# A last stage reordered, with the softmax exponentials taken head by head on ScalarE

### What does this kernel compute?

```python
x = x + conv_gated_block(layernorm(x))                # 1: in_proj, grouped conv, gate, small MLP, out_proj
# 2: cross attention, 8 heads, 64 keys per batch
scores = where(mask, q @ k.T / 8, -1e30)
x = x + (softmax(scores) @ v) @ Wo + bo               # rows with no valid key: zero before Wo
# 3: top-1 mixture, 8 experts that share one matrix, capacity 512 rows per expert
h = layernorm(x)
probs = softmax(h @ Wg); best = argmax(probs)
location = cumsum(one_hot(best)) - 1                  # running count over all 4096 rows
x = x + (location < 512 ? probs[best] : 0) * (h @ We + be)
```

### Which lines change?

In the attention part the scores are formed negated, VectorE takes the minimum for each head, GpSimd no longer subtracts it, and ScalarE takes eight exponentials with `scale=-1`, the minimum as bias and the sum accumulated, in place of one exponential and a sum on VectorE. In the mixture part the counting matmuls and all that hangs on them move one step later (`Y_AT` = 8), the addition to `seen` goes from VectorE to GpSimd, and `gf` and `gk` become `tensor_scalar`. The order within `step` changes on all five engines, and the tail has one step more. Declarations are left out.

```diff
@@ -1096,10 +1096,10 @@
         bias = cb_("bias", [P, 2, HEADS, KEYS])
         sc = cb_("sc", [P, 2, HEADS, KEYS])
         ex = cb_("ex", [P, 4, HEADS, KEYS])
-        mx, su, ri, rw = (cb_("mx", [P, 2, HEADS]), cb_("su", [P, HEADS]), cb_("ri", [P, HEADS]),
+        mx, su, ri, rw = (cb_("mx", [P, 2, HEADS]), cb_("su", [P, 2, HEADS]), cb_("ri", [P, HEADS]),
                           cb_("rw", [P, 2, HEADS]))
         lm, nl, eqp, pm = cb_("lm", [P, 1]), cb_("nl", [P, 1]), cb_("eqp", [P, E]), cb_("pm", [P, 1])
...
+        oh, seen = cb_("oh", [P, 2, E], BF16), cb_("seen", [P, E], BF16)
         e8, den, rden = cb_("e8", [P, E]), cb_("den", [P, 1]), cb_("rden", [P, 1])
...
 
-        LN2_AT, T2_AT, S_AT, PV_AT, WE_AT = 2, 3, 4, 6, 7
-        STEPS_TAIL = WE_AT
+        LN2_AT, T2_AT, S_AT, PV_AT, WE_AT, Y_AT = 2, 3, 4, 6, 7, 8
+        STEPS_TAIL = Y_AT
 
         def real(j):
...
@@ -1170,16 +1168,14 @@
             sp.dma_start(we_raw[:, :, :], We.rearrange(kn, p=P)).then_inc(w_landed["we"], 16)
 
             def step(b, k, j):
+                y = j(Y_AT)
+                if real(y):
+                    sp.wait_ge(yb_done, y + 1)
+                    sp.dma_start(out_v[(b - 1) * BSUBS + k], xr[:, k, :]).then_inc(out_stored[k], 16)
                 if not isinstance(b, int):
                     sp.wait_ge(out_stored[k], 16 * b)
                     sp.dma_start(xr[:, k, :], x1_dram[b * HALVES + k // SUBS, :, k % SUBS, :])\
                       .then_inc(x1_landed[k], 16)
-                y = j(WE_AT)
-                if real(y):
-                    sp.wait_ge(yb_done, y + 1)
-                    slot = (k - WE_AT) % RING
-                    yb = b if k >= WE_AT else b - 1
-                    sp.dma_start(out_v[yb * BSUBS + slot], xr[:, slot, :]).then_inc(out_stored[slot], 16)
 
 
             steps(sp, step, lambda sp: sp.wait_ge(x1_stored, 16 * TILES))
...
@@ -1211,10 +1207,6 @@
                     pe.wait_ge(xn2_done, t - AHEAD + 1)
                     at_least(pe, t2_lo, t - AHEAD)
                     transpose4(T2_B, xn2[:, (k - T2_AT) % 2, :], t2_tr)
-                if real(w):
-                    pe.wait_ge(xn3_done, w + 1)
-                    at_least(pe, t3_lo, w)
-                    transpose4(T3_B, xn3[:, (k - WE_AT) % 2, :], t3_tr)
                 if real(s):
                     sb_ = b if k >= S_AT else b - 1
                     if isinstance(b, int) and s == 0:
@@ -1227,6 +1219,16 @@
                         rows = xT[:, :, :, s * P:(s + 1) * P]
                     at_least(pe, sc_done, s)
                     product3(pe, S_B[:, :], pairs(rows, batch_of(m_w, sb_), KD)).then_inc(s_done, 1)
+                if real(w):
+                    pe.wait_ge(xn3_done, w + 1)
+                    at_least(pe, t3_lo, w)
+                    transpose4(T3_B, xn3[:, (k - WE_AT) % 2, :], t3_tr)
+                if real(y):
+                    pe.wait_ge(oh_done, y + 1)
+                    pe.wait_ge(seen_done, y + 1)
+                    pe.matmul(LOC_B[:, 0:E], tri[:, :], oh[:, (k - Y_AT) % 2, :], start=True, stop=False)
+                    pe.matmul(LOC_B[:, 0:E], ones_b[:, :], seen[:, :], start=False, stop=True)\
+                      .then_inc(loc_done, 1)
                 if real(p):
                     pb_ = b if k >= PV_AT else b - 1
                     if isinstance(b, int) and p == 0:
...
                     product3(pe, WE_B[:, :], pairs(x3, we_w, KD)).then_inc(we_done, 1)
-                    pe.wait_ge(oh_done, w + 1)
-                    at_least(pe, kept_done, w)
-                    pe.wait_ge(seen_done, w + 1)
-
-                    pe.matmul(LOC_B[:, 0:E], tri[:, :], oh[:, :], start=True, stop=False)
-                    pe.matmul(LOC_B[:, 0:E], ones_b[:, :], seen[:, :], start=False, stop=True)\
-                      .then_inc(loc_done, 1)
 
             def all_loaded(pe):
                 pe.wait_ge(m_landed[1], 16 * (B - 1))
@@ -1289,12 +1284,14 @@
                 if fresh(l):
                     normalise(l - AHEAD, k % 2, xr[:, (k - LN2_AT) % RING, :], xn2, rs2, nb2, nb2_done, t2_tr, xn2_done)
                 if real(s):
-                    act.wait_ge(sub_done, s + 1)
+                    q = (k - S_AT) % 2
+                    act.wait_ge(mx_done, s + 1)
                     at_least(act, pt_tr, s - 3)
-                    act.activation(ex[:, (k - S_AT) % 4, :, :], sc[:, (k - S_AT) % 2, :, :], ACT.Exp)\
-                       .then_inc(ex_done, 1)
-                if real(p):
-                    normalise(p, k % 2, xr[:, (k - PV_AT) % RING, :], xn3, rs3, nb3, nb3_done, t3_tr, xn3_done)
+                    at_least(act, ri_done, s - 1)
+                    for h in range(HEADS):
+                        e = act.activation(ex[:, (k - S_AT) % 4, h, :], sc[:, q, h, :], ACT.Exp, scale=-1.0,
+                                           bias=mx[:, q, h:h + 1], accum_out=su[:, q, h:h + 1])
+                    e.then_inc(ex_done, 1)
                 if real(w):
                     act.wait_ge(r_done, w + 1)
                     act.wait_ge(nl_done, w + 1)
@@ -1302,6 +1299,8 @@
                     at_least(act, rden_done, w)
                     act.activation(e8[:, :], R_B[:, 0:E], ACT.Exp, bias=nl[:, :], scale=S_SCALE,
                                    accum_out=den[:, :]).then_inc(den_done, 1)
+                if real(p):
+                    normalise(p, k % 2, xr[:, (k - PV_AT) % RING, :], xn3, rs3, nb3, nb3_done, t3_tr, xn3_done)
                 if isinstance(b, int) and s == 2:
                     split_weights()
 
...
                                        hbias[:, tb_, :].rearrange("p (h n) -> p h n", h=HEADS),
                                        maskb[:, t, :].unsqueeze(1).to_broadcast([P, HEADS, KEYS]), ALU.add)\
                         .then_inc(bias_done, 1)
-                if real(s):
-                    q = (k - S_AT) % 2
-                    pool.wait_ge(mx_done, s + 1)
-                    pool.tensor_tensor(sc[:, q, :, :], sc[:, q, :, :],
-                                       mx[:, q, :].unsqueeze(2).to_broadcast([P, HEADS, KEYS]),
-                                       ALU.subtract).then_inc(sub_done, 1)
+                if fresh(l):
+                    factors(l - AHEAD, k % 2, va2, nm2, rs2, nb2, va2_done, nm2_done, rs2_done, xn2_done, nb2_done)
+                if real(l):
+                    if fresh(l):
+                        pool.wait_ge(xn2_done, l - AHEAD + 1)
+                    else:
+                        pool.wait_ge(xn_done, TILES * SUBS + l + 1)
+                    r = xr[:, (k - LN2_AT) % RING, :]
+                    pool.tensor_tensor(r, r, bo_row[:, :], ALU.add).then_inc(bo_done, 1)
+                if real(y):
+                    pool.wait_ge(gk_done, y + 1)
+                    pool.wait_ge(seen_done, y + 1)
+                    pool.tensor_tensor(gbe[:, :], be_row[:, :], gf[:, :].to_broadcast([P, D]), ALU.mult)\
+                        .then_inc(gbe_done, 1)
+                    pool.wait_ge(gbe_done, y + 1)
+                    pool.wait_ge(y_done, y + 1)
+                    r = xr[:, k, :]
+                    pool.tensor_tensor(r, r, gbe[:, :], ALU.add).then_inc(yb_done, 1)
+                    pool.wait_ge(loc_done, y + 1)
+                    pool.tensor_tensor(seen[:, :], seen[:, :], oh[:, (k - Y_AT) % 2, :], ALU.add).then_inc(seen_done, 1)
                 if real(p):
                     factors(p, k % 2, va3, nm3, rs3, nb3, va3_done, nm3_done, rs3_done, xn3_done, nb3_done)
                 if real(s):
@@ -1344,25 +1355,8 @@
                     pool.tensor_tensor(ex[:, q, :, :], ex[:, q, :, :],
                                        rw[:, (k - S_AT) % 2, :].unsqueeze(2).to_broadcast([P, HEADS, KEYS]),
                                        ALU.mult).then_inc(pr_done, 1)
-                if real(l):
-                    if fresh(l):
-                        pool.wait_ge(xn2_done, l - AHEAD + 1)
-                    else:
-                        pool.wait_ge(xn_done, TILES * SUBS + l + 1)
-                    r = xr[:, (k - LN2_AT) % RING, :]
-                    pool.tensor_tensor(r, r, bo_row[:, :], ALU.add).then_inc(bo_done, 1)
-                if real(w):
-                    if isinstance(b, int) and w == 0:
-                        pool.wait_ge(w_landed["be"], 16)
-                    pool.wait_ge(gk_done, w + 1)
-                    at_least(pool, yb_done, w)
-                    pool.tensor_tensor(gbe[:, :], be_row[:, :], gf[:, :].to_broadcast([P, D]), ALU.mult)\
-                        .then_inc(gbe_done, 1)
-                    pool.wait_ge(gbe_done, w + 1)
-                    pool.wait_ge(y_done, w + 1)
-                    r = xr[:, (k - WE_AT) % RING, :]
-                    pool.tensor_tensor(r, r, gbe[:, :], ALU.add).then_inc(yb_done, 1)
-
+
+            pool.wait_ge(w_landed["be"], 16)
             pool.wait_ge(c_mask, 1)
             pool.wait_ge(landed["small"], 16 * SMALL)
```

(90 more changed lines are left out.)

### Where does the old version spend its time?

The page is one execution under the profiler, slowest core; times in us unless marked ns, Lnnn a source line. Parts: engine busy times, 40 slices in busy tenths (PEclk is TensorE's granted clock), DMA queues, the critical chain, the costliest instruction groups (busy, mean ns, idle before and its releaser), DMA issues.

```text
span 1416.1 us, 20388 instructions
## 1 busy us (share of the span) xinstructions
PE 1324.4 (94%) x7112; PEld 688.7 (49%) x7112; DVE 896.7 (63%) x2075; ACT 473.1 (33%) x895; POOL 517.8 (37%) x509
## 2 busy tenths in 40 slices
PE   7889999999999999999999999999969888878896
PEld 5335544554554554554454455455424434434443
DVE  5866743852753773564484275285359989989995
ACT  1554431431422432342243143143223323323331
POOL 1003420430440331241143044033067767767773
PEclk9999999999999999999999999999999999999999
DMA  8770001001000100100100100103221111111100
GB/s 285 227 264 31 1 1 60 1 0 60 1 1 24 37 1 1 61 1 0 60 1 0 60 1 1 60 1 149 89 97 46 45 46 45 45 45 45 45 25 36
DMA packets 33288, 70.79 MB, mean 50 GB/s; under 512 B 4016, under 2 KB 12976, under 8 KB 30256
## 3 DMA queue, kind: packets, MB, share of 16 engines
q1 hardware_dynamic: 33200, 69.65, 14.0%
HBM read 44.48 MB, written 25.17 MB: 49 GB/s over the span
## 4 chain that ended last, share of the span: by engine, by line
PE 64%; DVE 25%; issue 4%; DMA 3%; ACT 2%; POOL 1%; SPq 1%; DVEq 0%; POOLq 0%; ACTq 0%
PE bank L67 20%; PE bank L69 20%; PE bank L68 20%; DVE bn L1386 3%; DVE gk L1477 2%; DVE seen L1472 2%; DVE xs L1435 2%; DVE prT L1398 1%; DVE xs L1482 1%; DVE sc L1423 1%; DVE su L1455 1%; DVE x3T L1398 1%; DMA vw_scratch<-xT 1%; DVE x2T L1398 1%; PE bank L172 1%
## 5 line engine op out<-in xcount | busy, mean ns | idle before, releaser
L67 PE MATMUL bank<-xT,in_w 128*128 128x512 f16 x512 | 194.0, 379 | 1.7 <-DVE xT L209 1.7
L69 PE MATMUL bank<-xT,in_w 128*128 128x512 f16 x512 | 194.0, 379 | 0.0
L68 PE MATMUL bank<-xT,in_w 128*128 128x512 f16 x512 | 194.0, 379 | 0.0
L1051 POOL TENSOR_TENSOR hsum<-hsum,hh 128x512 f32<-128x512 f32 x56 | 71.3, 1273 | 208.9 <-DVE hh L950 208.9
L1046 POOL TENSOR_TENSOR hsum<-zero,hh 128x512 f32<-128x512 f32 x8 | 10.2, 1274 | 354.5 <-DVE hh L950 354.5
L1272 ACT ACTIVATE xn<-xs,nb,rs 128x512 f32<-128x512 f32 x60 | 48.9, 814 | 190.6 <-POOL nb L1319 190.5
L954 DVE SCALAR_TENSOR_TENSOR hT<-hh,hT 128x512 f16<-128x512 f32 x64 | 77.4, 1209 | 44.5 <-ACT hT L876 44.5
L67 PE MATMUL bank<-hT,conv_fc_w 128*128 128x512 f16 x256 | 97.0, 379 | 0.0
L68 PE MATMUL bank<-hT,conv_fc_w 128*128 128x512 f16 x256 | 97.0, 379 | 0.0
L69 PE MATMUL bank<-hT,conv_fc_w 128*128 128x512 f16 x256 | 97.0, 379 | 0.0
L67 PE MATMUL bank<-out_w,hT 128*128 128x512 f16 x256 | 97.0, 379 | 0.0
(11 more groups left out here) (233 smaller groups left out, 3227.9 us busy)
## 6 DMA issues: line engine op xcount, KB each, us to landing
xs<-in_x_dram SPq DMA_DIRECT2D x8, 1024.0 KB, 5.2
x_scratch<-xs SPq DMA_DIRECT2D x8, 1024.0 KB, 3.9
out_dram<-xs SPq DMA_DIRECT2D x32, 256.0 KB, 2.0
xs<-x_scratch SPq DMA_DIRECT2D x24, 256.0 KB, 3.1
m_scratch<-raw SPq DMA_DIRECT2D x16, 256.0 KB, 2.8
vw_scratch<-xT SPq DMA_DIRECT2D x16, 256.0 KB, 3.8
in_w<-m_scratch SPq DMA_DIRECT2D x4, 1024.0 KB, 7.0
conv_fc_w<-vw_scratch SPq DMA_DIRECT2D x4, 1024.0 KB, 7.0
```

The costliest lines, as they stand in the source:

```text
L67: pe.matmul(out, l_hi, r_hi, start=start and n == 0, stop=False)
L68: pe.matmul(out, l_hi, r_lo, start=False, stop=False)
L69: mm = pe.matmul(out, l_lo, r_hi, start=False, stop=stop and n == last)
L1051: pool.tensor_tensor(hsum[:, :], hsum[:, :], hh[:, g % 2, :], ALU.add).then_inc(h_sum, 1)
```

### How long did it take before?

| what | value |
|---|---|
| median of 3 runs | 1415.03 us |
| span of the profiled execution | 1416.1 us |
| busy over the span: PE, DVE, ACT, POOL | 1324.4, 896.7, 473.1, 517.8 us |
| DVE busy in the last ten of 40 slices, tenths | 5 9 9 8 9 9 8 9 9 5 |
| PE busy in the same slices | 9 6 9 8 8 8 7 8 8 6 |
| POOL busy in the same slices | 3 3 0 6 7 7 6 7 7 6 |
| ACT ACTIVATION_READ_ACCUMULATOR after the router's exponential | 0.19 us |

### What happened to the run time?

The changed kernel took 1375.63 us in the median of 4 runs (1374.86 to 1379.42), the kernel before 1414.32 us on the same chip (1411.09 to 1417.3).

The account below looks back on a forecast made before the run. VectorE paced the last stage at 11.33 us a step; afterwards a ring through in-order queues would hold it at about 10.3. 1415 - 30 + 2 = 1387 us, 8 times in 10 between 1370 and 1401.

Parts of the forecast that it names:

- VectorE sets the pace, and 2.7 us of 11.33 can be taken from it: Last stage: VectorE, busy 94.12 of 100 us, loses exponentials' sum 0.68, running count 1.00 and most of gate product's 1.15.
- A ring through the engines' queues: Last stage: chain between low parts of probabilities, VectorE 7.7 us, factors 0.75, normalisation 0.8, high part 0.6, handovers: about 10.3.
- TensorE's own work: Last stage: TensorE's step without its waits of 1.08 and 0.66 us, about 9.6 us; not expected to be reached.
- About 30 steps of that gain: Last stage: each step falls by 1.0 us, over some 30 steps 30 us.
- The tail term: End of the last stage: one extra step gives back 1 to 2 us.
- Eight exponentials of 0.35 to 0.45 us each, off the path: Last stage, ScalarE: 2.8 to 3.6 us for 0.63, beside PV, with ScalarE staying half idle.
- The side on which it could have been slower: Last stage: exponentials of 0.6 us or more and GpSimd's queue stretch the step to 11.5 us, 1421 us; slower by over 0.3%: 0.04.

### Why the direction was right and the gain was larger

The main cause of the gain is that VectorE, which set the pace of the last stage (busy 94 of 100 us), no longer waits out GpSimd's passes. The running count (8 columns) took 1.00 us and the gate product (one column) 1.15 us on VectorE in each step of 11.33 us. With these two alone changed, the count moved to GpSimd and the products written as `tensor_scalar`, and nothing reordered, the kernel took 1373.93 us against 1416.8: 43 us less, where the whole change brought 39. The same product in its old form took 1.23 us beside a GpSimd pass and 0.15 us beside none, and as `tensor_scalar` 0.20 us in the middle of a pass. What each of the two brings by itself was not tried. Point by point:

- **VectorE sets the pace, and 2.7 us of 11.33 can be taken from it.** Right. The forecast read the 1.15 us on a single element as a wait for a GpSimd pass, and that is what it is. The Trainium skill says in "GPSIMD Engine Reference", Specifications, that GpSimd shares its SBUF interfaces with VectorE and contends with VectorE instructions that have two SBUF inputs. By that rule the trace agrees: both instructions read two SBUF tensors and end when the pass ends, and the product as `tensor_scalar`, where one operand goes in as the scalar, takes 0.20 us beside a pass.
- **A ring through the engines' queues keeps the step at 10.3 us, a gain of 1.0 us.** This is the term that was mis-sized, and its path was right in part. In every second step the ring is as forecast, from the low part of the probabilities through VectorE, factors, normalisation and high part to the next low part, but it measures 9.72 us: the estimate had added handovers of 0.45 us, while a following instruction starts as the one before it ends or slightly earlier (the high part at 1216.20, while the normalisation is listed to 1216.29), and VectorE's part is 7.5, not 7.7 us. In the other steps the factors wait for GpSimd's own queue, three passes over 512 columns and the count, which is through 0.36 us after VectorE's variance; these take 9.98 us. The forecast's sum had the path through VectorE alone. The steps fell from 11.33 to 9.72 and 9.98 us, by 1.5 us and not 1.0. TensorE's own work, estimated as 9.6 us, is the other limit: with the new operations in the old order it was busy 99.60 of 100 us in steps of 9.74 us. Ring and TensorE are now as good as equal.
- **About 30 steps of that gain, less 1 to 2 us for the extra step of the tail.** The tail term was right: from the last residual addition to the end it is 18.05 us for 16.22 before. Two other terms were missing. The kernel before lost time at the two turns of its loop over batches (16.84 and 15.46 us where other steps took 11.33, so 9.6 us in all), and the changed kernel hardly does (10.10 us each). And the change moved GpSimd's wait for the output bias row to the head of the stage, where VectorE then waited 13.57 us for its first input; with that wait put back to its first use the kernel took 1363.59 us, 12 us less. The forecast had the moved line before it in the diff and gave it no price. Put together, 44 us from the steps and 9 from the turns, less 2 for the tail and 12 for the wait, give the 39 us measured. The two missing terms nearly cancel, so it is luck that the total came out nearer than its terms.
- **Eight exponentials of 0.35 to 0.45 us each, off the path.** The direction was right, the size a little high: they start 0.33 us apart (335 ns each), 2.7 us together, and ScalarE then still waits 1.4 us for its next instruction, the router's exponential. It is not half idle, as forecast, but busy 62.58 of 100 us. In the old order the softmax part brings 9.5 us (1373.93 us without it, 1364.44 with it), of which 7.6 lie at the two turns of the loop. With the softmax part put back in the new order the kernel took 1395.11 us, but for another reason than VectorE's sum of 0.68 us: GpSimd's subtraction then stands in the ring, with no gap from it to the factors of the layernorm.
- **The side on which it could have been slower.** It needed exponentials of 0.6 us and a step of 11.5 us; neither came. GpSimd's queue was the real risk in it, as the point before shows, but the change empties it by that same 1.04 us.
- **The new order.** The forecast credited it with nothing by itself. With the new operations it brings nothing: they took 1364.44 us in the old order and 1363.59 us in the new one with GpSimd's wait for the bias row at its first use. The old operations in the new order took 1414.64 us against 1416.51, but there steps shorter by 0.36 us, about 11 us in all, are hidden by the late start of the stage; without it the order would have brought some 10 us to the old operations, an estimate that no run tried.

### What carries over to other kernels?

The VectorE instructions on one and eight columns that took over a microsecond here were not slow but waited. Where you see such a one, look in the timeline for a GpSimd pass that ends with it, and rewrite the instruction so that one operand goes in as the scalar of a `tensor_scalar`, or move it to GpSimd. Before a reordering, try the new operations in the old order; here the order was most of the diff and, once the operations had changed, none of the gain. When VectorE gets shorter, look at GpSimd's queue too: here it closed every second step. A wait that is hoisted out of a loop to the head of an in-order queue is not free: price it by when its transfer lands, and leave it at its first use.

### What was not expected of the hardware?

The turn of the loop over batches cost VectorE a standstill of 3.4 to 4.6 us with no named releaser in three kernels: the one before, the old operations in the new order, and count and gate alone. It cost none in the other five. The instruction queue q14 moved 37 packets in each of these three and 27 to 30 in the others, and between 1100 and 1300 us 10 packets in the kernel before and 12 with count and gate alone, against 2 with the whole change. Six of the ten lie around the two standstills (1152 to 1160 and 1245 to 1256 us). That points to instructions being fetched again at the turn, but no run shows it. It is not simply the length of VectorE's program: two kernels with as many VectorE instructions as the one with count and gate alone have no standstill. What decides it was not tried and stays open. The Trainium skill gives, in "Advanced Engine Details and Errata", Control Flow Timing, about 51 ns for a branch that is always taken and about 108 ns for a compare-and-branch. No run here isolates a bare branch; by these figures the standstill is, as an estimate, thirty to ninety times as long.
